# Cross attention in fp16 halves, with its outputs kept as rows that are scaled on leaving PSUM

**Profile.** One profiled execution on the slowest core, in us unless ns is written; L12 is line 12 of the kernel. 1 busy time (PEld: TensorE's weight loads), 2 busy tenths in 40 slices (PEclk: granted clock), 3 DMA queues, 4 the chain that ended last, 5 costly groups with the idle time before them and its releaser, 6 DMA issues.

```text
span 1361.5 us, 54962 instructions
## 1 busy us (share of the span) xinstructions
PE 1148.7 (84%) x24489; PEld 757.0 (56%) x24489; DVE 900.5 (66%) x1957; ACT 675.0 (50%) x1271; POOL 381.5 (28%) x382
## 2 busy tenths in 40 slices
PE   3999968787677868888998698798899999799786
PEld 1444434665566656776887344445677774344433
DVE  4589872686767767886998422865465556776664
ACT  0352112455344535675676114475466665586661
POOL 0374712684368425862443001000000000000100
PEclk9999979898777869999999799899899999899897
DMA  9120210001010101020002374578000007797450
GB/s 366 35 91 24 75 58 24 24 14 35 10 44 15 36 4 48 17 59 13 0 0 94 145 253 153 212 296 304 18 1 0 1 1 262 259 366 303 167 204 16
DMA packets 22758, 137.91 MB, mean 101 GB/s; under 512 B 4784, under 2 KB 9776, under 8 KB 15488
## 3 DMA queue, kind: packets, MB, share of 16 engines
q1 hardware_dynamic: 17328, 127.58, 25.3%
q0 software_dynamic: 5328, 8.95, 2.0%
HBM read 130.72 MB, written 5.80 MB: 100 GB/s over the span
## 4 chain that ended last, share of the span: by engine, by line
PE 52%; DVE 17%; issue 10%; POOL 7%; ACT 7%; DMA 6%; DVEq 0%; POOLq 0%; ACTq 0%
PE ps_s L736 7%; DMA ring<-in_wstream 5%; PE ps_s L1083 4%; PE ps_pt L758 3%; PE ps_pt L746 3%; DVE ring L1804 3%; POOL sorted_d L465 3%; PE ps_vh L1121 3%; PE ps_pt L1110 2%; PE ps_o L1121 2%; POOL arena L500 2%; PE ps_o L899 2%; PE ps_s L899 2%; PE ps_s L716 2%; DVE arena L1623 2%
## 5 line engine op out<-in xcount | busy, mean ns | idle before, releaser
L1259 ACT ACTIVATE arena<-ps_s 128x512 f32<-128x512 f32 x264 | 153.1, 594 | 59.3 <-PE ps_s L736 58.3
L736 PE MATMUL ps_s<-wph,arena 64*30 64x64 f16 (+1 forms) x11264 | 171.1, 215 | 11.9 <-issue 11.3
L736 PEld LDWEIGHTS ps_s<-wph,arena 64*30 64x30 f16 x11264 | 145.1, 98 | 44.0 <-issue 40.9
L1804 DVE SCALAR_TENSOR_TENSOR ring<-ring,keysT 128x1024 f16<-128x1024 f32 x108 | 125.0, 1220 | 49.3 <-ACT keysT L1326 49.3
L465 POOL DMA_INDIRECT sorted_d<-arena,rowidx x128 | 129.4, 1011 | 33.6 <-issue 31.8
L513 POOL TENSOR_TENSOR small<-small 128x1 f32<-128x1 f32 (+1 forms) x11 | 6.1, 558 | 413.8 <-DVE small L1511 396.5
L500 POOL TENSOR_TENSOR arena<-ring 128x480 f16<-128x480 f32 (+1 forms) x88 | 91.2, 1058 | 101.0 <-DVE arena L1736 95.3
L1326 ACT ACTIVATE keysT<-ring 128x1024 f16<-128x1024 f32 x108 | 105.1, 1047 | 25.4 <-DMA ring<-in_wstream 25.3
L500 POOL TENSOR_TENSOR arena<-arena 128x480 f16<-128x480 f32 (+1 forms) x88 | 90.7, 1051 | 91.7 <-DVE arena L1736 83.2
L1279 ACT COPY arena<-ps_pt 128x256 f32<-128x256 f32 (+1 forms) x88 | 42.1, 479 | 117.9 <-PE ps_pt L758 117.9
L716 PE MATMUL ps_s<-arena 64*30 64x30 f16 x5632 | 69.3, 181 | 32.1 <-issue 23.5
(11 more groups left out here) (383 smaller groups left out, 2405.4 us busy)
## 6 DMA issues: line engine op xcount, KB each, us to landing
ring<-in_wstream SPq DMA_DIRECT2D x50, 2048.0 KB, 8.1
ring<-in_wstream SPq DMA_DIRECT2D x4, 1024.0 KB, 8.8
arena<-keys_d POOLq DMA_DIRECT2D x2, 2048.0 KB, 9.4
arena<-feat_d SPq DMA_DIRECT2D x10, 256.0 KB, 3.7
ring<-feat_d SPq DMA_DIRECT2D x10, 256.0 KB, 5.3
vals<-in_wstream SPq DMA_DIRECT2D x1, 2048.0 KB, 19.8
arena<-in_wstream SPq DMA_DIRECT2D x1, 2048.0 KB, 24.2
sorted_d<-arena,rowidx POOLq DMA_INDIRECT x128, 2.2
```

The source lines that it names most:

```text
L736: mm = nc.tensor.matmul(bank[32 * qd:32 * qd + TROWS, jj * O:(jj + 1) * O], xt[q, par, k, TROWS * a:TROWS * (a + 1)], wph[layer][q, k, hl, :],
L1259: nc.scalar.activation(y_sb[:, u % 2, 512 * i:512 * i + 512], y_bank[i % 2], ACT.Copy, scale=1.0 / WSCALE)\
L1804: V.scalar_tensor_tensor(low[:, q], raw[:, q], WSCALE, high[:, q], ALU.mult, ALU.subtract)\
```

**Old kernel.**

- median of 3 runs: 1362.3 us (1361.9 to 1368.4)
- the profiled execution: 1363.3 us, span 1361.5 us
- TensorE, VectorE, ScalarE, GpSimd busy: 84%, 66%, 50%, 28% of the span
- query, key and value projections of the cross attention (881.0 to 948.3 us): TensorE busy 62.2 us of 67.3, granted clock 0.92, DMA share 0.75, 281 GB/s
- attention tiles (963 to 1126 us): TensorE busy 160.7 us of 163.0, VectorE 85.7, ScalarE 98.5, granted clock 0.99, no DMA
- projections of the self-attention (1194 to 1250 us): TensorE busy 52.7 us of 56.0, clock 1.00, DMA share 0.94, 355 GB/s
- key projection with weights stationary (935.5 to 942.3 us): 96 matmuls, granted clock 0.75
- context keys and values in SBUF before the first tile: GpSimd idle from 881 to 1126 us

**Computes.**

```python
q = (hn @ Wq)                        # 128 tokens x 32 heads x 128
k = concat(ctx, hn) @ Wk             # 2 x 1088 rows, 4 heads of 128
v = concat(ctx, hn) @ Wv
for b in range(2):                   # 8 query heads share one key head
    for h in range(32):
        s = q[b, h] @ k[b, h // 8].T / sqrt(128)       # 64 x 1088
        o[b, h] = softmax(s) @ v[b, h // 8]            # 64 x 128
x = x + o.reshape(128, 4096) @ Wo
```

**Change tried.**

1. The queries, and the keys of both attentions, are projected with the weights stationary (`project_turned`): 96 matmuls of 128 columns for a chunk instead of 24 of 512, and no `turn`. The latent queries, keys and values of the cross attention leave PSUM as two fp16 halves, the high one by ScalarE, the low one by VectorE (`project_low`).
2. GpSimd splits the context keys and values into fp16 halves, 32 tiles of 128 x 512, three instructions each (`split_kv`), between its other work.
3. Scores, tail scores and outputs are three fp16 terms. The probabilities are not scaled ahead of the transposes: ScalarE copies the turned ones as a high half and VectorE subtracts it to form the low half (`x_probs_low`). The outputs have the probabilities stationary, so they are rows; ScalarE scales them by the reciprocal sum on the way out of PSUM (`x_rows_out`), and one more transpose (`x_out_turn`) turns them.
4. The orders in a tile become: TensorE out-turn n-2, turn n, scores n+2, outputs n-1; ScalarE out n-2, exp n+1, turned probabilities n, rows n-1; VectorE low output n-2, reciprocal n, low probabilities n, maximum n+2.

```diff
-TURNS = (["aq0", "aq1", "ak0", "ak1"] + [f"xq{i}" for i in range(8)] + [f"sq{i}" for i in range(8)] + ["sk0", "sk1"])
+TURNS = ["aq0", "aq1", "ak0", "ak1"]
+LOWED = [f"xq{i}" for i in range(8)] + ["xk", "xv"]
...
+            def split_kv(lo, hi):
+
+                for i in range(lo, hi):
+                    raw, low, high = kv_tile(i)
+                    if i:
+                        pool.wait_ge(S["kv_split"], i)
+                    nc.gpsimd.tensor_copy(kv_tmp, raw).then_inc(S["kv_hi"], 1)
+                    pool.wait_ge(S["kv_hi"], i + 1)
+                    nc.gpsimd.tensor_tensor(low, raw, kv_tmp, ALU.subtract).then_inc(S["kv_lo"], 1)
+                    pool.wait_ge(S["kv_lo"], i + 1)
+                    nc.gpsimd.tensor_copy(high, kv_tmp).then_inc(S["kv_split"], 1)
...
             powers(3 + RUNS)
+            split_kv(0, 12)
             for n in range(AGROUPS):
                 normalise(n)
             powers(4 + RUNS)
+            split_kv(12, 18)
             powers(5 + RUNS)
+            split_kv(18, 32)
             powers(6 + RUNS)
...
+                if g >= 2 and PROJ[g - 2] in LOWED:
+                    pe.wait_ge(S["proj_lo"], LOWED.index(PROJ[g - 2]) + 1)
+                elif g >= 2:
                     pe.wait_ge(S["proj_ev"], g - 1)
...
+            def project_turned(nm):
+
+                bank = bank_for(nm)
+                pe.wait_ge(S["hT_hi"], 2 * norms[0])
+                high, low, _ = split_parts(nm)
+                for d in range(4):
+                    out = bank[:, d * P:(d + 1) * P]
+                    for k in range(KT):
+                        c0 = 512 * (k % 2) + d * P
+                        if d == 0 and k % 2 == 0:
+                            pe.wait_ge(S["wide_lo"], PARTS * SPLIT.index(nm) + k // 2 + 1)
+                        nc.tensor.matmul(out, high[:, k // 2, c0:c0 + P], hTs[:, 0, k, :], start=k == 0, stop=False)
+                        nc.tensor.matmul(out, low[:, k // 2, c0:c0 + P], hTs[:, 0, k, :], start=False, stop=False)
+                    if d == 0:
+                        pe.wait_ge(S["hT_lo"], 2 * norms[0])
+                    for k in range(KT):
+                        c0 = 512 * (k % 2) + d * P
+                        mm = nc.tensor.matmul(out, high[:, k // 2, c0:c0 + P], hTs[:, 1, k, :], start=False, stop=k == KT - 1)
+                mm.then_inc(S["proj_ps"], 1)
...
-                project_split(f"xq{i}")
-                if i:
-                    turn(f"xq{i - 1}", sq[:, 512 * (i - 1):512 * i])
-            turn("xq7", sq[:, 512 * 7:512 * 8])
-            bank = bank_for("xk")
-            high, low, _ = split_parts("xk")
-            for h in range(4):
-                for k in range(KT):
-                    if h == 0:
-                        pe.wait_ge(S["wide_lo"], PARTS * SPLIT.index("xk") + k // 2 + 1)
-                    c0 = 512 * (k % 2) + h * P
-                    wh, wl = high[:, k // 2, c0:c0 + P], low[:, k // 2, c0:c0 + P]
-                    for i, (l, r) in enumerate(((wh, hTs[:, 0, k, :]), (wh, hTs[:, 1, k, :]), (wl, hTs[:, 0, k, :]))):
-                        mm = nc.tensor.matmul(bank[:, h * P:(h + 1) * P], l, r, start=(k, i) == (0, 0), stop=(k, i) == (KT - 1, 2))
-            mm.then_inc(S["proj_ps"], 1)
+                project_turned(f"xq{i}")
+            project_turned("xk")
             project_split("xv")
-            pe.wait_ge(S["proj_ev"], PROJ.index("xv") + 1)
-            pe.wait_ge(S["turn_ev"], TURNS.index("xq7") + 1)
+            pe.wait_ge(S["proj_lo"], len(LOWED))
+            pe.wait_ge(S["kv_split"], 32)
...
-                l = xqT[:, b, 8 * h + 2 * g:8 * h + 2 * g + 2, :].rearrange("p h n -> p (h n)")
-                for c in range(2):
-                    lo = b * KV + 512 * c
-                    mm = nc.tensor.matmul(ps_s[:, n % 2, c], l, keysT[:, h, lo:lo + 512], start=True, stop=True)
+                qh, ql = (xqTs[:, z, b, 8 * h + 2 * g:8 * h + 2 * g + 2, :].rearrange("p h n -> p (h n)") for z in range(2))
+                for i, (l, part) in enumerate(((qh, 1), (qh, 0), (ql, 1))):
+                    for c in range(2):
+                        lo = 1024 * c + 512 * part
+                        mm = nc.tensor.matmul(ps_s[:, n % 2, c], l, keys16[:, h, b, lo:lo + 512], start=i == 0, stop=i == 2,
+                                              skip_group_check=True)
                 mm.then_inc(S["t_s"], 1)
...
-                pe.wait_ge(S["t_norm"], n + 1)
+                pe.wait_ge(S["t_exp"], n + 1)
                 for j in range(3):
                     if n:
-                        pe.wait_ge(S["t_tev"], 3 * n - 2 + j)
+                        pe.wait_ge(S["t_plo"], 3 * n - 2 + j)
...
+                hb = slice(h * P, (h + 1) * P)
+                pe.wait_ge(S["t_plo"], 3 * n + 3)
                 for k in range(KVT):
                     if k < KVT - 1:
-                        l, r = vals[:, NBLK * b + k, h * P:(h + 1) * P], xpT[:, n % 2, k, :]
+                        (vl, vh), (ph, pl) = (vals16[:, NBLK * b + k, 512 * z:512 * z + 512] for z in range(2)), (xpTs[:, n % 2, z, k, :] for z in range(2))
                     else:
-                        l, r = vlat[64 * b:64 * b + 64, h * P:(h + 1) * P], xpT[64 * b:64 * b + 64, n % 2, k, :]
-                    mm = nc.tensor.matmul(x_bank[n % 2][:, 0:P], l, r, start=k == 0, stop=k == KVT - 1)
+                        q = slice(64 * b, 64 * b + 64)
+                        (vh, vl), (ph, pl) = (vlats[q, z, :] for z in range(2)), (xpTs[q, n % 2, z, k, :] for z in range(2))
+                    for i, (l, r) in enumerate(((ph, vh), (ph, vl), (pl, vh))):
+                        mm = nc.tensor.matmul(x_bank[n % 2][:, 0:P], l, r[:, hb], start=(k, i) == (0, 0), stop=(k, i) == (KVT - 1, 2))
                 mm.then_inc(S["t_pv"], 1)
...
+            def x_out_turn(n):
+                pe.wait_ge(S["t_row_ev"], n + 1)
+                nc.tensor.transpose(x_bank[n % 2][:, 2 * P:3 * P], xrow[:, n % 2, :], ident[:]).then_inc(S["t_ot"], 1)
+
+            for n in range(XTILES + 2):
+                if n == 0:
+                    pe.wait_ge(S["tail_ev"], 4)
+                if n >= 2:
+                    x_out_turn(n - 2)
+                if n < XTILES:
+                    x_turn(n)
                 if n + 2 < XTILES:
                     x_scores(n + 2)
-                x_outputs(n)
+                if 1 <= n <= XTILES:
+                    x_outputs(n - 1)
             pe.wait_ge(S["t_olo"], XTILES)
             for j in range(8):
                 output_chunk([f"xo{i}" for i in range(8)], j, soT)
 
             transpose_tokens(3)
-            for i in range(8):
-                project_split(f"sq{i}")
-                if i:
-                    turn(f"sq{i - 1}", sq[:, 512 * (i - 1):512 * i])
-            turn("sq7", sq[:, 512 * 7:512 * 8])
-            for nm in ("sk0", "sk1", "sv0"):
-                project_split(nm)
-            turn("sk0", sk[:, 0:512])
-            turn("sk1", sk[:, 512:N])
-            pe.wait_ge(S["turn_ev"], len(TURNS))
+            for nm in [f"sq{i}" for i in range(8)] + ["sk0", "sk1"]:
+                project_turned(nm)
+            project_split("sv0")
+            pe.wait_ge(S["proj_ev"], PROJ.index("sk1") + 1)
...
-                proj_out(f"xq{i}", sq[:, 512 * i:512 * i + 512])
-                if i:
-                    turn_out(f"xq{i - 1}", xqT[:, :, 4 * (i - 1):4 * i, :].rearrange("p b h n -> p h b n"))
+                proj_out(f"xq{i}", xqTs[:, 0, :, 4 * i:4 * i + 4, :].rearrange("p b h n -> p h b n"))
                 split_high(SPLIT[SPLIT.index("xq0") + i + 2])
-            turn_out("xq7", xqT[:, :, 28:32, :].rearrange("p b h n -> p h b n"))
-            proj_out("xk", keysT[:].rearrange("p h (b n) -> p h b n", b=B)[:, :, :, N:KV])
-            proj_out("xv", vlat)
+            proj_out("xk", keys16[:, :, :, 2 * N + 64:2 * N + 128])
+            proj_out("xv", vlats[:, 0, :])
...
+                    act.wait_ge(S["t_recip"], n - 1)
...
-                        nc.scalar.copy(xpT[:, n % 2, 4 * j:4 * j + 4, :], heads(ps_pt[:, j], P)).then_inc(S["t_tev"], 1)
+                        nc.scalar.copy(xpTs[:, n % 2, 0, 4 * j:4 * j + 4, :], heads(ps_pt[:, j], P)).then_inc(S["t_tev"], 1)
                     else:
                         q = slice(64 * (n // 16), 64 * (n // 16) + 64)
-                        nc.scalar.copy(xpT[q, n % 2, 8, :], x_bank[n % 2][q, P:2 * P]).then_inc(S["t_tev"], 1)
+                        nc.scalar.copy(xpTs[q, n % 2, 0, 8, :], x_bank[n % 2][q, P:2 * P]).then_inc(S["t_tev"], 1)
+
+            def x_rows_out(n):
+                act.wait_ge(S["t_pv"], n + 1)
+                act.wait_ge(S["t_recip"], n + 1)
+                nc.scalar.activation(xrow[:, n % 2, :], x_bank[n % 2][:, 0:P], ACT.Copy, scale=xsum[:, n % 2, 7:8])\
+                    .then_inc(S["t_row_ev"], 1)
 
             def x_out(n):
                 b, h, g = n // 16, n // 4 % 4, n % 4
```

(133 more changed lines are left out.)

2 lines of the change are left out of this document (removed).

**Effect.** Run time went up by 0.68%.

| | before | after |
|---|---|---|
| median | 1362.1 us (20 runs, 1354.8 to 1369.6) | 1370.8 us (20 runs, 1364.4 to 1377.0) |
| ratio to before | | 1.0068, 95% interval 1.005 to 1.0087 |
| span of the profiled execution | 1361.5 us | 1365.8 us |
| TensorE, VectorE, ScalarE, GpSimd busy | 84, 66, 50, 28% | 81, 70, 50, 36% |

The kernel became slower by about 9 us. Executions of one kernel differ by several us, also in parts of the program that are equal, so the two traces are compared by stages, each from the start of one kind of TensorE work to the next. The last column is the changed kernel without GpSimd's splitting, which the experiments come to.

A forecast was written before the change was run, and what follows sets the result against it. TensorE was taken to bound the attention tiles, TensorE and the weight stream the projections. Tiles costing 4 us, their start returning 3 and projections costing 4 to 5 summed to +5 us, 1367 us, range 1350 to 1385.

The forecast's parts named there:

- GpSimd's splitting of the context keys and values: GpSimd beside the projections: claimed only to end before the first attention tile, with no time charged for it.
- The attention tiles: 32 attention tiles: claimed to gain nothing from shorter TensorE work and to cost about 4 us more.
- a circle of exp, copy of the turned probabilities, low halves and maximum: Attention tiles: claimed that ScalarE and VectorE wait for each other in a cycle of 5.2 us a tile.
- The forecast for TensorE alone: Attention tiles: claimed TensorE needs about 4.6 us a tile, with turns, extra transpose and the wait for the rows' copy.
- The way to a faster kernel that the forecast named: Attention tiles follow TensorE's 4.6 us, chunks keep pace: 14 us less, about 1347 us; faster by over 0.5% given 0.23.
- The start of the tiles: First attention tiles: claimed that starting without scaling, with shorter tail scores, gives 3 us back.
- The projections with stationary weights: Projections: first quarter of columns needs the whole chunk, 4.0 us of matmuls after the last part; cost 4 to 5 us.

**Why the prediction's number held, and which of its reasons did not.**

The forecast was 5 us more, 1367 us, and the kernel became 9 us slower, 1370.8 us. The direction and the range held, but that is in part luck: a cost of about 12.5 us was put at nothing, and three other terms came out better than forecast and hid most of it.

**Main cause, missed: GpSimd's splitting of the context keys and values holds up VectorE's splitting of the weights.** The forecast said of GpSimd's work only that it ends before the first attention tile, and gave it no price. It does (the last copy starts at 942.89 us, the first tile's turn at 965.5). But it runs for 58.7 us beside the projections of the cross attention, where VectorE has to split a chunk of weights every 6.7 us (ten in 67.2 us). A quarter of a chunk, one VectorE instruction of 1.22 us alone, took 1.67 us on average in this stage, and VectorE, busy for 43.5 of 67.3 us before, was busy for 67.3 of 75.2. The stage of layer 0's base product, where GpSimd split six tiles beside VectorE's weight splits, grew from 22.6 to 27.6 us in the same way. With the splitting replaced by short memsets ahead of these stages, the two stages were 21.8 and 67.0 us and the kernel's ratio to before was 0.9976 instead of 1.0068, 12.5 us less. With the splitting alone added to the kernel before, the ratio was 1.0101, 14 us more. With the same 32 tiles split on GpSimd, but 20 of them ahead of the base product, the ratio was 1.0007. These three settle the cause of the loss.

The single instructions are sharper than the mean. Of the 36 weight splits between 882.9 and 958.1 us, 31 began while a GpSimd instruction was running, and each of these ended 1.07 to 1.08 us after that instruction had ended, however much of it had been left; they took from 1.35 to 2.18 us. The other 5 took 1.21 us. So VectorE waits for the end of the GpSimd instruction rather than sharing with it. Four instructions in a row, alternately of the two engines:

```profile
906.44 1.63 DVE L1860 SCALAR_TENSOR_TENSOR ring<-ring,arena 128x1024 f16<-128x1024 f32 x1
907.07 2.00 POOL L592 TENSOR_TENSOR vals<-vals,arena 128x512 f16<-128x512 f32 x1
907.99 2.17 DVE L1860 SCALAR_TENSOR_TENSOR ring<-ring,arena 128x1024 f16<-128x1024 f32 x1
909.14 1.49 POOL L594 COPY vals<-arena 128x512 f16<-128x512 f16 x1
```

GpSimd loses too: its cast, subtraction and copy take 0.61, 1.15 and 0.61 us where nothing of VectorE stands beside them, and 1.22, 1.77 and 1.31 us on average in this stretch.

The Trainium skill, SBUF — State Buffer, section "Who interferes with whom", says that a VectorE instruction with two SBUF inputs contends with a GpSimd instruction that reads SBUF, and that one of the two then blocks for the whole instruction of the other. The traces agree: the weight split reads the raw chunk and its high half, both in SBUF, and waited as above, while the low halves of the projected queries and keys, which take one input from PSUM, kept 0.41 to 0.42 us in the same stretch with and without GpSimd's work (VectorE, 882.9 to 958.1 us, after the change):

```profile
L1989 DVE SCALAR_TENSOR_TENSOR arena<-ps_s,arena 128x256 f16<-128x256 f32 x4 | 1.7, 414 | 1.0 <-ACT arena L1389 1.0
```

**The attention tiles: right.** The forecast named a circle of exp, copy of the turned probabilities, low halves and maximum, 5.2 us, as what eats TensorE's saving. TensorE's busy time in the tiles fell by 21.7 us, and the 32 tiles went from 163.2 to 164.5 us (4 us more were forecast). Most tiles take 4.93 us in the first batch, where five took 5.10 to 5.61, and 5.19 us in the second. The circle shows in the timeline of the changed kernel (ScalarE's tail of the exp, its copies, VectorE's low halves, the maximum, the next exp):

```profile
1040.16 0.19 ACT L1477 ACTIVATION_READ_ACCUMULATOR arena<-arena,xsum 128x1 f32 x1
1040.25 1.06 ACT L1487 CAST arena<-ps_pt 128x512 f16<-128x512 f32 x2
...
1040.86 1.29 DVE L2039 TENSOR_TENSOR arena<-ps_pt,arena 128x512 f16<-128x512 f32 x2 [1.55 <-ACT arena L1487]
...
1042.26 1.21 DVE L2004 TENSOR_REDUCE xsum<-ps_s 128x1 f32<-128x1024 f32 x1
...
1043.50 0.21 DVE L2005 TENSOR_SCALAR xsum<-xsum,arena 128x1 f32<-128x1 f32 x1
...
1043.75 1.12 ACT L1475 ACTIVATE arena<-ps_s,xsum 128x1024 f32<-128x1024 f32 x1 [0.30 <-DVE xsum L2005]
```

From one exp (1038.82 us) to the next (1043.75) it is 4.93 us, and each step starts as the one above it ends or, for the low halves, as the first copy ends. With three quarters of these low halves left out, a tile took 4.77 us, TensorE's own cycle, and the tiles 155.3 us. The forecast for TensorE alone, 4.6 us a tile, was close to it. It also says how little there was to eat: scores and outputs are 1.0 us shorter, but TensorE now waits 0.38 us for the copy of the rows and spends 0.33 us on one more transpose, so its cycle fell by 0.28 us only, from 5.05. The way to a faster kernel that the forecast named, 14 us less in the tiles, would have been about 8.

**The start of the tiles: right mechanism, wrong size.** 3 us were to come back; it was 7.4 (14.8 to 7.4 us from the first tail scores to the first turn, also in the kernel without splitting). Before the change the tail scores (against the 64 latent keys) and the first two tiles' scores occupied TensorE for 10.8 us, and then a maximum and the scaling of the first tile kept it waiting from 959.1 to 963.1 us. Afterwards TensorE is busy for 5.7 us and waits for 1.7: the fp16 tail scores take 0.9 us for eight tiles instead of 1.8, and without the scaling the first turn waits only for the first exp and the copies of the tail scores. The forecast named both and priced them together at 3 us; TensorE's work alone shrank by 5.1.

**The projections with stationary weights: oversized.** The forecast charged 4 to 5 us for both attentions' projections, because the first quarter of the columns now needs the whole chunk. Without the splitting on GpSimd the cross attention's projections took 67.0 us against 67.2 before, so no cost shows there. In the self-attention's projections, where GpSimd is idle in both kernels, it was 71.7 against 70.4; profiled executions of the variants lay between 71.6 and 75.4 us there (the 75.4 with the old projections), so no cost of more than a microsecond or two is shown.

In sum: about 12.5 us lost to the collision that was not priced, 7.4 us won at the first tiles where 3 were expected, and 1.3 us in the tiles and 1 or 2 in the projections of the 8 to 9 us that these were to cost. The first error alone would have put the time near 1380 us, so the closeness of 1367 to 1370.8 us says little for the forecast.

**What to carry to other kernels.**

Work moved to an idle engine is not free: look at what the neighbour does at that time and whether both read SBUF, and compare the time that the neighbour would be held with its slack in that stage. Here VectorE had 24 us free of 67; the new low halves of the projections' results took 7 of them and being held by GpSimd 17 more, the slack between two chunks was gone and the stage grew by 8 us. With 20 of the 32 tiles split ahead of both stages, most of them while VectorE waits for projections, the kernel showed no loss against the one before. And before counting what an engine saves in a loop, count what the change adds to that engine's own cycle, then walk the orders of the other engines around one turn of the loop and add up the circle. Here 1.0 us less matmul time in each of 32 tiles was worth 0.28 us once the copy of the rows and the extra transpose were in TensorE's cycle, and the circle of the other engines, 4.93 to 5.19 us, took that too.

**What the runs showed of the hardware.**

GpSimd can hold VectorE for the whole length of its instructions, even for two in a row: with two memsets of 6.93 us each on GpSimd beside the first layer norm, a VectorE instruction that takes 0.544 us otherwise started 0.09 us after the first memset and lasted 13.98 us, until the second had ended. It reads one SBUF tensor and per-partition scalars, and the memsets read none. The Trainium skill, SBUF — State Buffer, section "Who interferes with whom", says that VectorE in a 2-port mode contends with GpSimd and that the second to start blocks fully. The trace agrees on the blocking; no run shows whether this VectorE instruction was in such a mode.

VectorE's small subtraction of the turned probabilities works on partitions 0 to 63 for the first batch and 64 to 127 for the second. In the timeline of the changed kernel, a tile of the first batch:

```profile
1035.92 1.29 DVE L2039 TENSOR_TENSOR arena<-ps_pt,arena 128x512 f16<-128x512 f32 x2 [1.36 <-ACT arena L1487]
...
1037.13 0.27 DVE L2039 TENSOR_TENSOR arena<-ps_vh,arena 64x128 f16<-64x128 f32 x1
...
1037.33 1.21 DVE L2004 TENSOR_REDUCE xsum<-ps_s 128x1 f32<-128x1024 f32 x1
```

and one of the second:

```profile
1081.89 1.29 DVE L2039 TENSOR_TENSOR arena<-ps_pt,arena 128x512 f16<-128x512 f32 x2 [1.61 <-ACT arena L1487]
...
1083.21 0.29 DVE L2039 TENSOR_TENSOR arena<-ps_o,arena 64x128 f16<-64x128 f32 x1
...
1083.54 1.23 DVE L2004 TENSOR_REDUCE xsum<-ps_s 128x1 f32<-128x1024 f32 x1
```

In the first each overlaps the one before it by 0.07 to 0.08 us; in the second each starts 0.03 to 0.04 us after the one before it has ended, so the maximum starts 1.65 us after the first subtraction instead of 1.41. That is 0.24 us, against the 0.26 us by which the second batch's tiles are longer (5.19 and 4.93 us). That the partitions are the reason was not tested.
